# Zero fills ahead of the part stores, and two picking-row loads moved to ScalarE

### What does this kernel compute?

```python
def reference(x, ...):
    xn = _layernorm(x, axis=-1)
    s = _L0_attn_ref(xn, ...)
    g = _silu(_L0_ffn_ref(xn, ...))
    return x + s * g

def _L0_attn_ref(x, ...):
    qkv = (_layer_norm(x, ln1_g, ln1_b) @ Wqkv + bqkv)       # q, k, v: 16 heads of 16
    q = q * cos + _rotate_half(q) * sin                       # k alike
    scores = jnp.einsum('bhqd,bhkd->bhqk', q, k) / math.sqrt(hd)
    scores = jnp.where(causal, -jnp.inf, scores)
    attn_out = softmax(scores) @ v
    x = x + attn_out @ Wo + bo
    h = gelu(_layer_norm(x, ln2_g, ln2_b) @ W1 + b1) @ W2 + b2
    return x + h

def _L0_ffn_ref(x, ...):
    # each token goes to its first or second expert while that has room (512 each)
    y = gelu(xf @ w1[e] + b1[e]) @ w2[e] + b2[e]
    y_fb = gelu(xf @ sw1 + sb1) @ sw2 + sb2                   # tokens without a place
    return where(overflow, y_fb, y)
```

### Which lines change?

In each projection round the four zero fills are issued after the stores of v and ahead of the stores of q's and k's parts. Attention's first two picking-row loads (those of the first 512 keys) are issued by ScalarE, each behind three of its key loads, and no longer by SyncE.

```diff
@@ project_tokens, sync
                         sp.dma_start(scratch["v"]...).then_inc(v_out[j % 2], 16)
+                    for j in range(TPC):
+                        sp.dma_start(scratch["xs"].rearrange("(t p) (a d) -> t p a d", p=P, d=P)[bass.ds(TPC * c + j, 1), :, :, :].rearrange("t p a d -> (t p) a d"),
+                                     ZR[:, :].rearrange("p (a d) -> p a d", a=1).broadcast_to([P, D // P, P])).then_inc(cleared, 16)
                     for u in range(4):
                         sp.wait_ge(low_made, 4 * c + u + 3)
                         if u == 0:
                             sp.sem_inc(rows_made, 1)
                         sp.dma_start(scratch["qkp"]...).then_inc(p_out[u], 16)
-                    for j in range(TPC):
-                        sp.dma_start(scratch["xs"]..., ZR...).then_inc(cleared, 16)
                     sp.wait_ge(y_taken, 4 * (c + 2))
                     sp.dma_start(scratch["ysh"]..., YS[:, :, :]).then_inc(y_out, 16)
@@ attend, sync
                 load_q(0)
-                load_picks(0, 0, CH, 0)
                 for c in range(1, NC):
@@ attend, scalar
                     for r, _, a in TERMS:
                         act.dma_start(KS[0][TILE * t + r:TILE * t + r + HD, :, 0:CH].bitcast(F32),
                                       qk[a, 1, 0, t, :, :, 0:CH]).then_inc(kv_in[0][0], 16)
+                    act.dma_start(KS[0][TILE * t + MROW:TILE * t + MROW + MROWS, :, 0:CH].bitcast(F32),
+                                  scratch["pick"][:, :, 0:CH]).then_inc(kv_in[0][0], 16)
```

More of the change, by code:

```diff
@@ L161, in _ @@
                                      PT[:, u, :, :].bitcast(F32)).then_inc(p_out[u], 16)
-                    for j in range(TPC):
-                        sp.dma_start(scratch["xs"].rearrange("(t p) (a d) -> t p a d", p=P, d=P)[bass.ds(TPC * c + j, 1), :, :, :].rearrange("t p a d -> (t p) a d"),
-                                     ZR[:, :].rearrange("p (a d) -> p a d", a=1).broadcast_to([P, D // P, P])).then_inc(cleared, 16)
                     sp.wait_ge(y_taken, 4 * (c + 2))
```

### Where does the old version spend its time?

One profiled execution on the slowest core, in us unless ns is written; L12 is line 12 of the kernel. 1 busy time (PEld: TensorE's weight loads), 2 busy tenths in 40 slices (PEclk: granted clock), 3 DMA queues, 4 the chain that ended last, 5 costly groups with the idle time before them and its releaser, 6 DMA issues. The chain is left out here.

```text
span 2169.0 us, 50126 instructions
## 1 busy us (share of the span) xinstructions
PE 2084.1 (96%) x18844; PEld 1329.1 (61%) x18844; DVE 1913.9 (88%) x3755; ACT 1498.1 (69%) x2930; POOL 215.0 (10%) x287
## 2 busy tenths in 40 slices
PE   3999996999999999999999999999999989999998
PEld 2898984555455455455444544454444469998998
DVE  6989896999999999999999999999998446678887
ACT  4633331478788888888888888988988955554443
POOL 3111111010021300000000000000000000002444
PEclk9999996899999999999999999999999999999999
DMA  6232326212011111110002120010100054442322
GB/s 162 88 135 97 123 109 131 67 37 61 18 43 41 57 53 38 36 48 13 13 13 72 37 76 24 2 24 24 16 20 8 5 165 155 155 146 76 101 77 87
DMA packets 138306, 143.78 MB, mean 66 GB/s; under 512 B 36168, under 2 KB 101320, under 8 KB 137976
## 3 DMA queue, kind: packets, MB, share of 16 engines
q1 hardware_dynamic: 132624, 129.68, 20.6%
q0 software_dynamic: 3072, 8.39, 1.1%
q10 hardware_dynamic: 2432, 3.28, 0.5%
HBM read 88.17 MB, written 51.02 MB: 64 GB/s over the span
## 5 line engine op out<-in xcount | busy, mean ns | idle before, releaser
L1374 DVE TENSOR_REDUCE attn_MX<-psB 128x1 f32<-128x512 f32 (+3 forms) x2176 | 1286.4, 667 | 51.2 <-PE psB L1188 45.0
L1347 ACT ACTIVATE attn_PB<-psB 128x512 f32<-128x512 f32 (+3 forms) x2304 | 1120.5, 570 | 190.1 <-PE psB L1241 136.1
L1188 PE MATMUL psB<-KS,attn_QS 52*128 52x512 f32 (+3 forms) x1152 | 336.6, 441 | 19.6 <-DMA KS<-picking_rows 19.0
L1241 PE MATMUL psB<-attn_QS,KS 52*128 52x512 f32 (+3 forms) x1152 | 351.0, 433 | 1.0 <-ACT attn_PB L1347 0.7
L1188 PE MATMUL psB<-attn_KS,attn_QS 52*128 52x512 f32 (+3 forms) x1152 | 319.5, 417 | 0.0
L1241 PE MATMUL psB<-attn_QS,attn_KS 52*128 52x512 f32 (+3 forms) x1152 | 314.7, 436 | 0.1
L1262 PE MATMUL psB<-attn_PB,V 128*32 128x256 f32 (+5 forms) x3840 | 311.6, 411 | 0.1
L1262 PE MATMUL psB<-attn_PB,attn_V 128*32 128x256 f32 (+4 forms) x3912 | 307.9, 405 | 0.6 <-ACT attn_PB L1347 0.5
L1241 PEld LDWEIGHTS psB<-attn_QS,KS 52*128 52x128 f32 x1152 | 163.2, 184 | 205.0 <-DVE attn_MX L1374 117.8
L1241 PEld LDWEIGHTS psB<-attn_QS,attn_KS 52*128 52x128 f32 x1152 | 144.7, 184 | 186.4 <-DVE attn_MX L1374 84.9
L1188 PEld LDWEIGHTS psB<-KS,attn_QS 52*128 52x128 f32 x1152 | 169.5, 191 | 47.7 <-DVE attn_MX L1374 20.7
(11 more groups left out here) (238 smaller groups left out, 3131.1 us busy)
## 6 DMA issues: line engine op xcount, KB each, us to landing
W<-in_w SPq DMA_DIRECT2D x18, 1024.0 KB, 5.4
qk_parts<-proj_PT SPq DMA_DIRECT2D x32, 512.0 KB, 2.8
attn_QS<-qk_parts SPq DMA_DIRECT2D x192, 64.0 KB
v_rows<-proj_VA SPq DMA_DIRECT2D x32, 256.0 KB, 2.0
attn_KS<-qk_parts SPq DMA_DIRECT2D x96, 64.0 KB, 2.6
KS<-qk_parts SPq DMA_DIRECT2D x90, 64.0 KB, 2.7
XN<-in_x SPq DMA_DIRECT2D x8, 512.0 KB, 9.2
rows_by_place<-proj_ZR SPq DMA_DIRECT2D x32, 128.0 KB, 2.4
```

What stands on the lines that cost most here:

```text
L1188: mm = nc.tensor.matmul(ps[:, bank, at * width:(at + 1) * width], QS[rows, i % 4, b, j * P:(j + 1) * P], KS[w][rows, b, kc * CH:kc * CH + ...
L1241: mm = nc.tensor.matmul(ps[:, bank, r * P:CH], KS[w][rows, b, kb * P:(kb + 1) * P], QS[rows, i % 4, b, r * P:CH], start=True, stop=(kb < T ...
L1347: nc.scalar.activation(PB[:, u % RING, h, r * P:CH], ps[:, score_bank[s], r * P:CH], ACT.Exp, scale=HD ** -0.5).then_inc(expd, 1)
L1374: nc.vector.tensor_reduce(MX[:, m % 4, first:first + 2 * n - 1:2, kc], ps[:, job_bank[off], 0:n * w].rearrange("p (h n) -> p h n", h=n), A ...
```

### What were the times without the change?

| what | value |
| --- | --- |
| time, median of 3 (lowest to highest) | 2171.49 us (2169.0 to 2175.51) |
| the profiled execution: its time, its span | 2170.69 us, 2169.0 us |
| TensorE, VectorE, ScalarE, GpSimd busy | 96%, 88%, 69%, 10% of the span |
| TensorE's wait for the first picking rows | 17.3 us |
| its second wait for picking rows, until 367.22 us | 1.7 us |
| store of shared rows, issue to landing, last round | 3.3 us |
| granted clock, 318 to 341 us / 347 to 397 us | 1.00 / 0.50 |
| DMA engines busy, 341 to 347 us | 91% |

### What was expected?

The prediction took TensorE to bound the kernel nearly everywhere, with only its pause between projection and attention open to the change. Its terms, 2.6 + 1.3 = 3.9 us sooner, led to 2167.5 us, range 2163 to 2172.

### Did it help?

The edit hardly moved the run time (-0.21%).

| | before | after |
| --- | --- | --- |
| median | 2171.05 us (20 executions) | 2168.57 us (20 executions) |
| lowest to highest | 2169.0 to 2180.93 us | 2166.28 to 2171.23 us |
| executions over 2174 us | 7 of 20 | 0 of 20 |
| profiled execution: time, span | 2170.69 us, 2169.0 us | 2171.23 us, 2169.5 us |

The ratio is 0.9979, 95% interval 0.9970 to 0.9988: faster, by less than 0.3%. The medians are 2.5 us apart; the ratio says some 4.6 us (0.0021 x 2171), because the kernel before has a tail of late executions and the kernel after has none. Both have to be explained. The profiled execution of after is its slowest of 20, so the two spans don't show the gain; stretches of the two traces do.

What follows compares the result with a forecast made beforehand.

Steps and rivals of the forecast that it cites:

- the 3.9 us in its sum: Pause between projection and attention: 2.6 us from the fills plus 1.3 us from the picking rows, 3.9 us in all.
- The first term: End of last projection round: with the fills ahead of the part stores, the shared rows' store goes out 2.6 us earlier.
- The second term: Start of attention: picking rows issued by ScalarE about 1.3 us sooner, SyncE's later key loads also up by 1.27 us.
- The rest of the kernel only shifts: After attention's start: VectorE's earlier start carries on, and the second pause, 1.70 us, moves by 3.9 us without new cost.
- The way to end slower: Attention's start: picking rows land no sooner, clock's return about 10 us later, giving 2174 us; slower by over 0.3%: 0.05.

### Why was the prediction right or wrong?

It forecast 2167.5 us, within 0.3%, and the change took 2168.57 us against 2171.05 us, a ratio of 0.9979 (0.9970 to 0.9988). The gain has two sources, and the prediction had only the first. That its number came within 1.1 us is in part luck: of the 3.9 us in its sum 1.4 us arrived at the first attention matmul, and a gain that it did not have made up for some of the rest.

- **The main cause of the lower median is the earlier start of attention, and it comes from the zero fills alone.** In the last projection round they no longer stand between the part stores and the store of the shared rows. That store goes out 0.5 us behind the last projection matmul, where it was 3.3 us, and attention's first load 5.0 us behind it, where it was 7.2 us. With the fills moved alone, TensorE's pause between the stages fell from 17.3 to 15.1 us and the median to 2168.4 us, the same as with the whole change. Four of those 12 executions were over 2174 us, so that the ratio of this run, 0.9995, has an interval (0.9977 to 1.0014) that holds 1; but the other eight lie from 2166.9 to 2169.1 us, and the lowest of all 89 of the kernel before is 2168.8 us.
- **The first term, 2.6 us, was right in mechanism and 0.4 us too large.** The store went out 2.8 us earlier, but its own way grew: from its issue to attention's first load it is 4.5 us where it was 3.9 us, since it now stands directly behind the last stores of q's and k's parts and lands 1.7 us behind the last of them (344.52 and 346.26). Measured at the first load: 2.2 us.
- **The second term failed.** It read the start of the first attention matmul as issue time of the picking rows plus a fixed way, and so gave 1.3 us to issuing them on ScalarE's queue. With that half alone the pause was 17.9 us, no shorter than the 17.3 us of before, and the median 2171.1 us against 2171.5 us. In the whole change the pause fell by 1.4 us, not by 3.9 us. The first queries, keys and picking rows all cross DMA engines that are full (busy share 1.00 and 1.11 in the two halves of 349 to 355 us, 0.92 and 1.01 before), so an earlier place at one issuer changes little, and the releaser that the profile names only passed from the picking rows to a zero row of the queries. SyncE's loads of the second 512 keys also moved up by 1.3 us into the same stretch: with these held back, the pause of the whole change fell from 15.9 to 14.8 us (with the fills alone from 15.1 to 14.5 us), and TensorE paid for it with a wait of 5.8 us for these keys. That they take their share from the first loads is likely by these two pairs, and not shown: profiles of one piece of code differ by 1.0 us. The Trainium skill, page "DMA: Bandwidth & Descriptors", section "Queues, rings and completion order", says that the queues of SyncE and ScalarE are rings on the same 16 DMA engines, which each engine serves in turn. The pause of 17.9 us with the loads moved to ScalarE's queue, where it was 17.3 us, agrees with that.
- **"The rest of the kernel only shifts" failed, in favour of the change.** About a third of the executions of the kernel before are late (29 of 89 over 2174 us, 2179.4 us on average), and none of 32 with the change. When the first row maxima are there, SyncE moves them into the query tile, and TensorE bridges that time with 56 warm-up matmuls. Before, two loads of 128 KB that nobody needs for almost 300 us stood in the same queue 7.5 us ahead of that move, and TensorE got the rows 4.9 us after its issue, just behind the warm-up. The change brings these loads 3.3 us nearer to projection's end and the move only 1.4 us, so they stand 9.4 us ahead, and the move lands under the warm-up (4.0 us or less). In every profile with these loads ahead of it the move lands 0.4 to 0.8 us behind the second of them (before at 402.18 behind 401.70, after at 400.68 behind 400.00). Where the move comes too late, TensorE pauses just after its clock has come back. In a profiled execution of 2178.8 us (fills moved and the next keys held back) it idled for 2.05 us there and then ran at 0.50, 1.2 GHz, for most of 20 us. That the queue place is the cause is shown by the kernel before with only these two loads issued behind the move: no wait, 12 executions from 2169.6 to 2171.1 us, where 6 of 17 of the kernel before were late in the same set. That the late executions of the kernel before itself are such falls of the clock is argued: none of them was profiled, and the profiled execution waited only 0.25 us and kept its clock, but the late ones' mean granted clock is 0.970 to 0.980 where the others have 0.979 to 0.982 (the 69 executions for which it is kept).
- **The two together give the sum.** Without the executions over 2174 us the medians are 2170.9 and 2168.5 us, 2.4 us apart. In the profiles 1.4 us of this are there at the first attention matmul and 2.2 us at the first score matmul (61.2 us behind projection's end before, 59.0 us after, 58.9 us in a second profile): the wait of 0.25 us for the row move is gone, and the warm-up is over 0.6 us sooner, as the clock came back 3.0 us into it and not 4.4 us. Whether that last part is the change's doing is not shown: with code that is the same up to there, the kernel with the two big loads behind the move had 3.5 us. The late ones add 29/89 x (2179.4 - 2170.9) = 2.8 us to the mean of the kernel before. The means of all executions, 2173.64 (89) and 2168.38 us (32), are 5.3 us apart.
- **The way to end slower** had the picking rows land no sooner, which was so, and the clock come back 10 us later, which was not: in the profiles it comes back during the warm-up matmuls, near 401.1 us before and 399 us after.

What stays open: why the two big loads take 11.7 us from issue to landing in the kernel before and 12.8 us with the fills alone, so that TensorE had the rows 4.9 us after the move's issue in the one and 5.9 us after it in the other, although the loads stood 7.9 us ahead of the move there and not 7.5 us. Then, why no execution of the whole change is late although the move landed just as the warm-up ended (400.68 and 400.73) in one of its two profiles, and 0.7 us ahead of that end in the other. And whether ScalarE's picking rows cost the start anything: the pause is 15.9 and 16.0 us against 15.1 us with the fills alone, and the medians without late executions are 2168.5 and 2167.9 us, but profiles of one piece of code differ by 1.0 us.

### What carries over to other kernels?

Between two stages, look for the last transfer that the barrier waits for and take everything off its queue that could have gone earlier. Where the DMA engines are full, moving a load to another issuer may buy nothing, as here (2171.1 us against 2171.5 us). Sending later what is not yet needed can help, but only if it still comes in time: two loads not needed for 300 us were held back with profit, the next keys were not (2172.9 us with the whole change). And search a queue for large loads without hurry ahead of a small, urgent move: they may cost little in the median and still make a third of the executions late, so compare the whole distribution, not two profiles.

### What did the runs show of the hardware?

In one profile a pause of TensorE of 2 us just behind a return of the clock was followed by a fall that cost far more than the pause, in another it was not; each of these cases is a single profile. After 1.9 us idle (fills alone, profiled at 2169.1 us) the clock stayed at 1.00. After 2.9 us (whole change with the hold) it was at 0.93 from 404 to 408 and at 0.64 from 408 to 412 us, then full. After 2.05 us it was at half for most of 20 us (the execution took 2178.8 us, the median of the six of that kernel under 2174 us is 2172.0 us), while the windows show TensorE busy for all of 408 to 430 us. The Trainium skill, page "TensorE: Matmul & The Clock Gate", section "What's actually happening", says that full speed is granted for recent activity and that the moment of the switch varies from run to run. The second is seen here: the clock came back 4.4 us into the warm-up matmuls in the kernel before, and 3.5 us into them in a kernel with the same code up to there. The length of the stretch at half shows that a TensorE that is busy by the records can still be left at half.
